# A recurrent memory stage: loop over groups of tiles against one unrolled sequence of pieces

### What does this kernel compute?

```python
xn = _layernorm(x)
# memory: k, q (normalised), v, importance i, nu and path weights p from xn; then a scan over t
pred = (q_t @ fH + q_t @ sH) * 0.5
surprise = sigmoid(sum((v_t - pred) ** 2))
fH = fast_alpha * fH + (1 - fast_alpha) * (k_t v_t^T - k_t (k_t @ fH)^T)
sH = slow_alpha * sH + (1 - slow_alpha) * (i_t > 0.5) * (k_t v_t^T - k_t (k_t @ sH)^T)
ns = ns + (surprise > 0.7) * (nu_t - ns) * 0.1
o  = p_t[0] * (q_t @ fH) + p_t[1] * (q_t @ sH) + p_t[2] * ns
s  = (rmsnorm(o) * norm_w) @ Wo.T
g  = silu(experts(xn))              # 8 experts of 256 rows: silu(x w1) * (x w3), then w2
x  = x + s * g
xn = _layernorm(x)
x  = x + encoder_block(xn) * silu(ternary_ffn(xn))
```

### What does the change do?

The constants phase is gone as a phase: its loads are issued in the order of first use, and its computation stands in the memory stage (pieces `alpha0`, `alpha1`, `tern0` to `tern3`). The loops over the groups are unrolled in full. A function `memory_order` lists every piece of all four groups once, and each engine walks this one list; a step's semaphore value is a constant. The pieces of a group's chain, output, projection and setup stand between levels: the first pair's chain in its own group's second pair, the second pair's chain in the next group's first pair, the projections of the next group in the second pair, the output of a group in the next group's levels and its last three pieces (`out8` to `out10`) two groups on. Some buffers are doubled over the groups (kqv, nuT, kd, gsil, coef), and PSUM banks are assigned anew: both tiles of a pair share one bank for the solution, so VectorE adds for both at once (128x512 in place of two 128x256), and setup copies are joined in the same way. In the last but one level the transposed squares, which nothing reads, are left out. TensorE waits for VectorE's addition only ahead of the solution's matmuls, behind the squares. The copies of x into `xg` and of the outputs into the kept arrays are gone.

```diff
+class Marks:
+    def __init__(self, sem, names):
+        self.sem, self.names, self.next = sem, names, 0
+        self.value = {name: k + 1 for k, name in enumerate(names)}
+        assert len(self.value) == len(names)
+    def at(self, name):
+        return self.sem, self.value[name]
+    def ends(self, name):
+        assert self.names[self.next] == name, (name, self.names[self.next])
+        self.next += 1
+        return self.sem, 1
...
+def memory_order():
+    order = [("loads",)]
+    order += [(piece, 0) for piece in ("stats", "alpha0", "norm", "feat", "alpha1", "hid", "kq", "nu", "unit", "path")]
+    order += [(f"setup{n}", 0, 0) for n in range(3)]
+    for g in range(NG):
+        for k in range(LEVELS):
+            order += [("level", g, 0, k, 0), ("level", g, 0, k, 1), ("experts", g, k)]
+            if g >= 2 and k < 3:
+                order.append((f"out{8+k}", g - 2))
+            if g and k < 5:
+                order.append(("chain", g - 1, 1, k))
+            if g == 0 and k < 4:
+                order.append((f"tern{k}",))
+            if g and k == 6:
+                order.append(("out0", g - 1))
+            if k >= 4:
+                order.append((f"setup{k-4}", g, 1))
+            if g + 1 < NG and k >= 5:
+                order.append((("stats", "norm")[k - 5], g + 1))
+        for k in range(LEVELS):
+            order += [("level", g, 1, k, 0), ("level", g, 1, k, 1)]
+            if g + 1 < NG and k < 6:
+                order.append((("feat", "hid", "kq", "nu", "unit", "path")[k], g + 1))
+            if g:
+                order.append((f"out{k+1}", g - 1))
+            if 1 <= k < 6:
+                order.append(("chain", g, 0, k - 1))
+            if g + 1 < NG and k >= 5:
+                order.append((f"setup{k-5}", g + 1, 0))
+        if g + 1 < NG:
+            order.append(("setup2", g + 1, 0))
+    for k in range(5):
+        if k < 3:
+            order.append((f"out{8+k}", NG - 2))
+        order.append(("chain", NG - 1, 1, k))
+    order += [(f"out{k}", NG - 1) for k in range(11)]
...
-    SECOND = ["c0", "c1", "sx", "c2", "c3", "sn", "c4", "e0", "sp", "e1", "sk", "e2", "e3", "sv", "e4", "e5", "su",
-              "e6", "sq", "e7", "e8", "e9"]
...
+    POWER, SOL = (banks[2], banks[6]), banks[3]
+    EX, CH, PA, PB, OUT = banks[0], banks[1], banks[4], banks[5], banks[7]
+    half = lambda bank, i: bank[:, (i % 2) * 2 * P:(i % 2 + 1) * 2 * P]
+    both = lambda pair: slice(TILES[pair][0], TILES[pair][1] + 1)
+    def kd_bank(pair, stage):
+        return (EX if pair == 0 else PB if stage == 2 else PA)[0:DS, 0:2 * DS]
...
+        for loads, loaded in ((x_loads, x_loaded), (alpha_loads, alpha_loaded), (proj_loads, proj_loaded)):
+            for dst, s in loads:
+                sp.dma_start(dst, s, allow_slow_non_contiguous=True).then_inc(loaded, 16)
+        expert_weights(0)
+        for loads, loaded in ((tern_loads, tern_loaded), (late_loads, late_loaded)):
+            for dst, s in loads:
+                sp.dma_start(dst, s, allow_slow_non_contiguous=True).then_inc(loaded, 16)
...
+        def setup(stage, g, pair):
+            if stage == 0:
+                pe.wait_ge(*dve_m.at(f"kqn{g}"))
+                if pair == 0:
+                    pe.wait_ge(*act_m.at(f"nu{g}"))
+                else:
+                    pe.wait_ge(*act_m.at(f"nt0{g}.0"))
+                    if g:
+                        hold(pe, held, *dve_m.at(f"ss{g-1}.2"))
+                for i in TILES[pair]:
...
+        def level(g, pair, k, t):
+            i = TILES[pair][t]
+            if k == 0:
+                pe.wait_ge(*act_m.at(f"nt0{g}.{pair}"))
+                N = [np_[:, i, s, 0, :] for s in range(2)]
+                NTr = [nt0[:, i % 2, s, :] for s in range(2)]
+            else:
+                pe.wait_ge(*act_m.at(f"lv{g}.{i}.{k-1}"))
+                N = [lv[:, i % 2, k % 2, s, :] for s in range(2)]
+                NTr = [lv[:, i % 2, k % 2, 2 + s, :] for s in range(2)]
+            out = POWER[i % 2]
+            if k < LEVELS - 1:
+                for s in range(2):
+                    mm(out[:, s * P:(s + 1) * P], NTr[s], N[s], start=True, stop=True)
+            if k < LEVELS - 2:
+                for s in range(2):
+                    mm(out[:, (2 + s) * P:(3 + s) * P], N[s], NTr[s], start=True, stop=True)
+            if k == 0:
+                pe.wait_ge(*pool_m.at(f"x0{g}"))
+                if g or pair:
+                    pe.wait_ge(*dve_m.at(f"x{g}.0.{LEVELS-1}" if pair else f"x{g-1}.1.{LEVELS-1}"))
+            else:
+                pe.wait_ge(*dve_m.at(f"x{g}.{pair}.{k-1}"))
+            for s in range(2):
+                xin = (x0[:, i, s] if k == 0 else xs[:, i, k % 2, s]).rearrange("p a d -> p (a d)")
+                ins = mm(half(SOL, i)[:, s * P:(s + 1) * P], N[s], xin, start=True, stop=True)
+            ins.then_inc(*pe_m.ends(f"lev{g}.{i}.{k}"))
...
+        def ternary(stage):
+            if stage == 0:
+                pe.wait_ge(tern_loaded, 16 * len(tern_loads))
+                mm(OUT[0:NC, 0:NREL], relb[:], onehot[:], start=True, stop=True).then_inc(*pe_m.ends("table"))
+            if stage == 1:
+                pe.wait_ge(*dve_m.at("wsum1"))
+                mm(OUT[:, 0:2], c["ones"][:], wsum[:], start=True, stop=True).then_inc(*pe_m.ends("mean"))
+        pe.wait_ge(alpha_loaded, 16 * len(alpha_loads))
+        for piece, *at in ORDER:
...
+        def setup(stage, g, pair):
+            if stage == 1:
+                if g == 0:
+                    own("minus1")
+                dve.wait_ge(*pe_m.at(f"gp{g}.{pair}"))
+                if g:
+                    dve.wait_ge(*pe_m.at(f"pred{g-1}.{TILES[pair][1]}"))
+                v.tensor_tensor(np_[:, both(pair), 0].rearrange("p i a t -> p i (a t)"), PB[:].rearrange("p (i n) -> p i n", i=2),
+                                c["decay"][:, 0, :].unsqueeze(1).broadcast_to((P, 2, 2 * P)), ALU.mult)
+                for i in TILES[pair]:
+                    ins = v.scalar_tensor_tensor(np_[:, i, 1].rearrange("p a t -> p (a t)"), half(PB, i), uslow[:, i:i + 1], c["decay"][:, 1, :],
+                                                 ALU.mult, ALU.mult)
+                ins.then_inc(*dve_m.ends(f"np{g}.{pair}"))
+        def level(g, pair, k, t):
+            if t == 0:
+                return
+            dve.wait_ge(*pe_m.at(f"lev{g}.{TILES[pair][1]}.{k}"))
+            xin = (x0[:, both(pair)] if k == 0 else xs[:, both(pair), k % 2]).rearrange("p i s a d -> p i (s a d)")
+            v.tensor_tensor(xs[:, both(pair), (k + 1) % 2].rearrange("p i s a d -> p i (s a d)"), SOL[:].rearrange("p (i n) -> p i n", i=2),
+                            xin, ALU.add).then_inc(*dve_m.ends(f"x{g}.{pair}.{k}"))
...
+            if stage == 3:
+                dve.wait_ge(*act_m.at(f"ns{g}"))
+                dve.wait_ge(*pool_m.at(f"c2{g}"))
+                v.tensor_tensor(srcc[:].rearrange("p t s d -> p (t s) d"), src[:].rearrange("p t s d -> p (t s) d"),
+                                coef2[:, g % 2].rearrange("p t s -> p (t s)").unsqueeze(2).broadcast_to((P, GT * 5, DS)), ALU.mult).then_inc(*dve_m.ends(f"srcc{g}"))
+                own(f"srcc{g}")
+                v.tensor_reduce(o[:], srcc[:].rearrange("p t s d -> p t d s"), AX.X, ALU.add).then_inc(*dve_m.ends(f"o{g}"))
+                own(f"o{g}")
+                v.tensor_tensor(osq[:], o[:], o[:], ALU.mult).then_inc(*dve_m.ends(f"osq{g}"))
+                own(f"osq{g}")
+                v.tensor_reduce(oss[:], osq[:], AX.X, ALU.add).then_inc(*dve_m.ends(f"oss{g}"))
...
+        def level(g, pair, k, t):
+            if k < LEVELS - 1:
+                width = 4 if k < LEVELS - 2 else 2
+                i = TILES[pair][t]
+                act.wait_ge(*pe_m.at(f"lev{g}.{i}.{k}"))
+                nc.scalar.copy(lv[:, i % 2, (k + 1) % 2, 0:width].rearrange("p a t -> p (a t)"), POWER[i % 2][:, 0:width * P]).then_inc(*act_m.ends(f"lv{g}.{i}.{k}"))
...
-def constants_phase(nc, ctx, sb, sem, banks, c, w, keep, state, nlast, d):
...
         with ExitStack() as phase:
-            constants_phase(nc, phase, *allocators(phase), banks, c, w, keep, state, nlast, d)
-        with ExitStack() as phase:
-            memory_and_ffn_phase(nc, phase, *allocators(phase), banks, c, w, keep, state, nlast,
-                                 d["ffn_w1"], d["ffn_w3"], d["ffn_w2"])
+            memory_and_ffn_phase(nc, phase, *allocators(phase), banks, c, w, keep, state, nlast, d)
```

More of the change, by code:

```diff
@@ L81, in memory_and_ffn_phase @@
+def memory_and_ffn_phase(nc, ctx, sb, sem, banks, c, w, keep, state, nlast, d):
     R4 = range(GT)
-    xg = sb("xg", [P, GT, D], F32)
+    FE = [(e, k) for e in range(EPG) for k in range(len(FCH))]
+    TILES = [(0, 1), (2, 3)]
     stats0 = sb("stats0", [P, GT, 6], F32)
@@ L217, in memory_and_ffn_phase @@
[L217 to L228, removed]
@@ L229, in memory_and_ffn_phase @@
-    b = banks
+    table = sb("table", [NC, NREL], F32)
```

(283 more changed lines are left out.)

955 lines of the change are left out of this document (382 added, 573 removed), and 13 rows, old and new, of the table STEPS_OF.

### What does the profiler show before the change?

How to read it: one execution, slowest core, us unless ns; L and a number is a source line. 1 busy time by engine, 2 the same in 40 slices (tenths; PEclk the granted TensorE clock), 3 DMA queues, 4 the chain that set the end, 5 groups by cost and what they waited for, 6 DMA issues and landing times. The chain is left out here.

```text
span 1521.6 us, 25332 instructions
## 1 busy us (share of the span) xinstructions
PE 1266.5 (83%) x7318; PEld 613.1 (40%) x7318; DVE 966.8 (64%) x1467; ACT 732.7 (48%) x1376; POOL 203.9 (13%) x269
## 2 busy tenths in 40 slices
PE   2795895895895378888999999999999999999953
PEld 1683683683683177771222222222222222222232
DVE  4235335335335445558888878888788887888856
ACT  1331431431431111115777767777677776777720
POOL 0201201201211533320000000000000000000023
PEclk9996795895895588887999999999999999999975
DMA  5400100100100330001112212013221121200200
GB/s 104 57 2 0 49 0 0 49 0 0 49 0 0 46 34 0 0 0 31 31 16 18 31 33 31 19 15 31 33 31 17 18 30 32 31 21 14 29 4 28
DMA packets 113742, 35.58 MB, mean 23 GB/s; under 512 B 101235, under 2 KB 112931, under 8 KB 113622
## 3 DMA queue, kind: packets, MB, share of 16 engines
q1 hardware_dynamic: 113622, 34.19, 15.1%
HBM read 29.35 MB, written 4.81 MB: 22 GB/s over the span
## 5 line engine op out<-in xcount | busy, mean ns | idle before, releaser
L1093 DVE TENSOR_REDUCE mxp<-ps 128x1 f32<-128x1024 f32 x524 | 623.3, 1221 | 122.2 <-PE ps L975 122.0
L1076 ACT ACTIVATE prob<-ps 128x512 f32<-128x512 f32 x1024 | 533.0, 604 | 180.7 <-PE ps L985 180.7
L985 PE MATMUL ps<-qb,kb 75*128 75x512 bf16 x1027 | 322.1, 390 | 7.8 <-ACT prob L1076 4.1
L1024 PE MATMUL ps<-prob,vh 128*32 128x512 f32 x2048 | 276.2, 612 | 0.0
L973 PE MATMUL ps<-kb,qb 64*128 64x512 bf16 x524 | 205.7, 393 | 22.6 <-DVE mxp L1093 16.7
L975 PE MATMUL ps<-ks,qs 64*128 64x512 bf16 x524 | 205.7, 393 | 0.0
L973 PEld LDWEIGHTS ps<-kb,qb 64*128 64x128 bf16 x524 | 48.4, 92 | 336.8 <-issue 246.4
L985 PEld LDWEIGHTS ps<-qb,kb 75*128 75x128 bf16 x1027 | 76.3, 97 | 163.1 <-ACT prob L1076 76.7
L696 ACT COPY lv<-ps 128x512 f32<-128x512 f32 x96 | 56.0, 586 | 96.1 <-PE ps L360 96.1
L1163 POOL CAST nms<-nmT 16x128 bf16<-16x128 f32 x17 | 4.9, 286 | 710.2 <-DVE nmT L1099 710.2
L543 DVE TENSOR_TENSOR xs<-ps,xs 128x256 f32<-128x256 f32 x96 | 40.1, 423 | 64.9 <-PE ps L360 64.7
(11 more groups left out here) (272 smaller groups left out, 1328.3 us busy)
## 6 DMA issues: line engine op xcount, KB each, us to landing
qb<-qk_parts SPq DMA_DIRECT2D x162, 32.0 KB
kb<-qk_parts SPq DMA_DIRECT2D x162, 32.0 KB
qs<-qk_parts SPq DMA_DIRECT2D x144, 32.0 KB
ks<-qk_parts SPq DMA_DIRECT2D x144, 32.0 KB
qk_parts<-qkparts SPq DMA_DIRECT2D x16, 192.0 KB, 2.8
bias<-rel_table SPq DMA_DIRECT2D x16, 120.0 KB
w1e<-in_ffn_w SPq DMA_DIRECT2D x8, 176.0 KB, 2.9
w3e<-in_ffn_w SPq DMA_DIRECT2D x8, 176.0 KB, 3.0
```

The lines of the kernel that those rows point to most:

```text
L985: return mm(ps[:, EB + (j * NU + u) % ER, :], kb[j][0:KR, kt * P:(kt + 1) * P], qb[j][0:KR, q0:q0 + 512], start=True, stop=True)
L1024: ins = mm(ps[32 * n:32 * n + VW, OB, :], vh[:, j, kt, :], prob[:, v % RING, n, :], start=(v % HV == 0), stop=(v % HV == HV - 1))
L1076: nc.scalar.activation(prob[:, u // QUAD % RING, u % QUAD, :], ps[:, EB + (j * NU + u) % ER, :], ACT.Exp).then_inc(*act_s.ends(f"e{j}.{u}"))
L1093: return v.tensor_reduce(mxp[:, h % 2, f, pair:pair + 1], ps[:, bank:bank + 2, :].rearrange("p a t -> p (a t)"), AX.X, ALU.max)
```

### What were the times without the change?

| | |
|---|---|
| time, median of 3 runs | 1523.62 us (1523.04 to 1527.51) |
| profiled execution | 1523.4 us, span 1521.6 us |
| TensorE matmul busy | 1266.5 us, 83% of the span |
| VectorE busy | 966.8 us, 64% |
| ScalarE busy | 732.7 us, 48% |
| GpSimd busy | 203.9 us, 13% |
| mean granted TensorE clock | 0.885 of full speed |

### What was expected?

TensorE was taken to set the pace only during the solve's levels, with short round trips elsewhere. Start 48, groups 310 and tail 42 us make 400 where 505 stood, about 105 less: 1416 us, range 1378 to 1455.

### Faster or slower?

New time over old: 0.9291, so faster.

| | before | after |
|---|---|---|
| time, median of 4 runs | 1525.44 us (1523.04 to 1527.51) | 1417.4 us (1414.2 to 1419.85) |
| ratio, 95% interval | | 0.9291 (0.9265 to 0.9317) |
| span of the profiled execution | 1521.6 us | 1412.2 us |
| span start to the first solve addition | 51.5 us | 44.5 us |
| from there to the last remainder `r` of the stage | 448.8 us | 349.6 us |

A forecast was written before the change was run, and what follows sets the result against it.

The forecast's parts named there:

- a row of short round trips between engines: Chain, output and projection behind a group's levels: 52.7 us from last level to next decay product, to go between levels.
- the clock follows from the gaps: Memory stage: TensorE's clock, 0.87 in the levels and 0.61 behind them, should stay high in the denser order.
- A full group: One group of the memory stage: 80 us, 25% above TensorE's work at full clock; the first group 70 us.
- start 48: Ahead of the groups: about 48 us in place of 58, with part of the constants beside the loads.
- groups 310: All four groups of the memory stage: 70 us for the first, 80 us for each full one, 310 us together.
- tail 42: Behind the groups: the last chain and output stay serial, some 42 us.
- the step down to 1416: Whole kernel: about 105 us less than before, taken as 1416 us.
- The transposed squares left out: Solve levels: the last level's transposed squares go, some 8 us.
- The new waits: Between levels: in-order VectorE has output sums (1.49 and 2.32 us) ahead of a solve addition that TensorE waits for.
- The strongest way to a slower kernel: Each of 56 levels waits on its slowest inserted piece, 9 us each: kernel about 1613 us; chance of slower 0.03.

### Why was the prediction right?

**The main cause is the order.** The kernel is 108 us faster because the chain, projection, output and setup of a group now stand between the levels of the solve instead of behind them. With the old order put back, and of the rest only the waits for shared PSUM banks fitted to it, the kernel took 1505.4 us against 1417.4: 88 us are the order's. With only the output pieces moved out of the levels into blocks of their own it took 1466.1 us, so 49 us hang on them. The other 39 us are a remainder, put down to the second pair's chain, the projections and the setup; no run moved these alone.

Of the other 20 us the traces place 10 in the start: with the old order and the constants merged into the stage the first addition came at 41.4 us, before at 51.5. One more lies between the stage and the gate phase (9.2 us for 10.3), and 6 behind it, in phases that the change leaves as they are (1005.3 us for 1011.1; the other executions here took 1004.8 to 1009.9 us). No run shows a cause for these.

**How the order acts.** The prediction said that this work is a row of short round trips between engines, in which TensorE mostly waits, and that it fits between levels, where TensorE has other matmuls. In the stage's body TensorE was idle for 117 us and busy for 332 with the old order, and idle for 58 and busy for 292 with the new one, over the same matmuls. So by the trace 60 us are idle time and 40 us are shorter busy time, at a clock that was granted at 0.76 of full speed in the one and 0.88 in the other. That the clock follows from the gaps is borne out in part: matmuls that nobody reads, put into the old order's gaps, made the kernel 8.6 us faster and the stage's body 14.4 us shorter, though the added matmuls by themselves could only delay. But with the output in blocks of its own the body had 45.6 us more idle time and only 8.6 us more busy time, so a gap does not cost the clock the same everywhere. How much of the 40 us a dense order could win back without removing the waits stays open. The Trainium skill, "TensorE: Matmul & The Clock Gate", section "What's actually happening", says that the throttled clock is the default and activity releases it; the stretches of the changed kernel at 0.93 up to the end of the last level and at 0.60 behind it agree. A stretch of the kernel with the filled gaps, in which TensorE was busy for 17.2 of 18 us at a clock of 0.53, is not explained by it.

**The group.** A full group was put at 80 us, a quarter above TensorE's work at full clock (65 us, read from two stretches that cover 102 of a group's 113 us), and the first at 70. The whole group in fact held 87.0 x 0.79 = 69 us of such work before and 73.9 x 0.92 = 68 us after, and the third group's 85.3 us are a quarter above that. The additions show 65.4, 81.4 and 85.3 us for the first three groups and 65.9 us for the last one's levels: 298 us where 310 was said.

**The terms that were off, and cancelled.** The sum was start 48, groups 310, tail 42: 400 us where 505 stood. Measured are 44.5, 298.1 and 51.5: 394.1 us where 500.3 stood, so 106 us less where 105 was said. The mechanism and the size are right; a miss of 1.4 us on the kernel's time is luck, since terms that were off by 12 and 10 us met with opposite signs. By its own sum the forecast would have been 1523.6 - 105 = 1418.6 us; the step down to 1416 has no term.
- The tail behind the last level was put at 42 us and takes 51.5: the third group's last three output pieces stand there among the last chain's steps. With these pieces in a block ahead of it the tail took 44.2 us.
- The start was put at 48 us for 58. The first addition comes at 44.5 us; before, it came at 51.5 and not at 58, so the gain is 7 us and not 10. With all constants computed ahead of the first group the first addition came 12.4 us later and the kernel was 6.5 us slower.
- The transposed squares left out (of the last but one level, not the last) were credited with 8 us, without a term of their own in the sum. With them put back the kernel took 1416.0 us, no difference that the runs can tell: by the trace more than half of them ran in time that was idle.
- No price was named for the rest of the change's lighter work, and in the stage's body none shows: with the old order the body of the stage took 449.4 us, as in the kernel before (448.8), though it was unrolled and had fewer, wider instructions.

**The new waits.** The prediction feared that VectorE, which takes its instructions in order, has the output sums ahead of an addition that TensorE needs. That delay is there (2.1 us in the level looked at), but TensorE had the next group's projections to run and idled for 0.27 us. In the last group, which has none, it idled for 2.2 us at the same place. So the fear was right as a mechanism, and small because of what stands beside it. What remains sits at the seams: VectorE works through the residual of the output, its statistics and its normalised rows before the decay product of the next pair, and TensorE waits 6.9 us for it, with 3.2 us more for the next group's normalised rows: 10.1 of the 11.4 us it idles in a group. The strongest way to a slower kernel, 9 us for each of 56 levels, did not come about; they take 298.1 / 56 = 5.3 us each, seams included.

### What carries over to other kernels?

Where one stage saturates an engine and the next is a row of dependent short steps, price the second by its length in the timeline, not by its busy time, and lay its steps into the first (here mostly one step to a level of the solve). The gain is less than that length, since the carrier's steps grow: here an output block that lay open for 30.5 us cost 24.2 and 20.4 us in two groups, and 9.9 us where part of it only left the tail. With all pieces moved, four tenths of the body's gain appeared as shorter matmuls at a higher clock; with the output pieces alone it was one sixth. The Trainium skill, "Perfetto Trace Analysis", section "Optimization Strategy", says that interleaving regimes in which different engines are the most contended may help, and these runs agree: 88 us by the order alone. Instructions taken out of an engine that still waits elsewhere, as the squares were, should be credited with nothing until a run shows it.

### What was not expected of the hardware?

The clock fell without a long gap. In the kernel with the old order and unread matmuls in TensorE's gaps, TensorE idled for less than 1 us at a time between 196 and 209 us (its waits were 0.88, 0.99, 0.22 and 0.38 us) and was busy for 17.2 of the next 18 us, yet had a clock of 0.53 there. 28 of the 60 matmul records of that stretch are 64 columns wide, the others wider. In the changed kernel it came the other way round: between 212 and 228 us, with a wait of 3.17 us close to the end, the clock stayed at 1.00, and the fall came behind it, in four fully busy microseconds. The rows give start and end, length, busy time of TensorE's matmuls and weight loads, VectorE, ScalarE and GpSimd, then the granted clock:

```profile
212.00:228.00 16.00, 12.83 (x95) 11.05 (x94) 9.57 (x31) 4.59 (x10) 2.82 (x4) 1.00 0.27 69
228.00:232.00 4.00, 4.00 (x24) 4.00 (x23) 0.69 (x1) 0.58 (x1) 0.00 (x0) 0.57 0.32 99
```

Here the price of the gap was paid by the matmuls that followed it, the first level of the next pair. What made the clock fall in the first case no run shows.
